# Order of loads, activation tables and caps at the start of a two-layer gated attention and mixture-of-experts kernel

## What was changed

Five things are reordered, and one function is computed in another way.

- SP issues `cond` ahead of `vec`, and the first batch of `side` ahead of `x`.
- POOL sets `inner` and the ends of `decay_t` first instead of last.
- ACT starts with the table that has exp and ln. Sigmoid of the sum of `cond` is made as 1 / (1 + exp(-s)): DVE caps s from below at -80, ACT takes exp, DVE adds 1 and takes the reciprocal. These are three more instructions on DVE.
- Sigmoid of x moves on ACT behind `inverse(0)` and the second `spread_decay`, in two parts (batch 0, then the rest), with a table load ahead and one behind.
- The caps of k for batches 1 to 3 move on DVE from ahead of the first scan to behind `numerator`, and their exponential on ACT from ahead of `inverse(0)` to behind the sigmoid of x.

```diff
         @block.sync
+            eng.dma_start(cond[:, :, :], A["cond"].rearrange("(o b) t -> o b t", o=1).broadcast_to([P, B, TD])).then_inc(sem("cond_in"), 16)
             eng.dma_start(vec[:, :], A["vec"]).then_inc(sem("vec_in"), 16)
-            eng.dma_start(cond[:, :, :], A["cond"].rearrange("(o b) t -> o b t", o=1).broadcast_to([P, B, TD])).then_inc(sem("cond_in"), 16)
+            eng.dma_start(side[:, :, 0:T], A["side"][:, :, 0:T]).then_inc(sem("side_in"), 16)
             eng.dma_start(x[:, :, :], A["x"]).then_inc(sem("x_in"), 16)
-            eng.dma_start(side[:, :, 0:T], A["side"][:, :, 0:T]).then_inc(sem("side_in"), 16)
...
         @block.scalar
-            eng.wait_ge(sem("tf_sum"), 1)
-            eng.activation(tf[:, :], tf[:, :], ACT.Sigmoid).then_inc(sem("tf_made"), 1)
-            eng.wait_ge(sem("x_in"), 16)
-            eng.activation(sig[:, :, :], x[:, :, :], ACT.Sigmoid).then_inc(sem("sig_made"), 1)
             eng.preload_act_table_set("natural_log_exp_and_others")
...
+            eng.wait_ge(sem("tf_sum"), 2)
+            eng.activation(tf[:, :], tf[:, :], ACT.Exp, scale=-1.0).then_inc(sem("tf_made"), 1)
             eng.wait_ge(sem("k_capped"), 1)
...
             bonus_exp(0, 0, 0, 0)
+            inverse(0)
+            spread_decay(0, 1, 1, 1)
+            eng.wait_ge(sem("x_in"), 16)
+            eng.activation(sig[:, :, tok(0)], x[:, :, tok(0)], ACT.Sigmoid).then_inc(sem("sig_made"), 1)
+            eng.activation(sig[:, :, T:], x[:, :, T:], ACT.Sigmoid).then_inc(sem("sig_made"), 1)
+            eng.preload_act_table_set("natural_log_exp_and_others")
             eng.wait_ge(sem("k_capped"), 2)
             eng.activation(ek[:, 0, 1:, :, :], ek[:, 1, 1:, :, :], ACT.Exp).then_inc(sem("k_exp"), 1)
-            inverse(0)
-            spread_decay(0, 1, 1, 1)
...
         @block.vector
             eng.tensor_reduce(tf[:, :], cond[:, :, :], AX.X, ALU.add).then_inc(sem("tf_sum"), 1)
+            eng.wait_ge(sem("tf_sum"), 1)
+            eng.tensor_scalar(tf[:, :], tf[:, :], -80.0, None, ALU.max).then_inc(sem("tf_sum"), 1)
...
             eng.wait_ge(sem("tf_made"), 1)
+            eng.tensor_scalar(tf[:, :], tf[:, :], 1.0, None, ALU.add).then_inc(sem("tf_parts"), 1)
+            eng.wait_ge(sem("tf_parts"), 1)
+            eng.reciprocal(tf[:, :], tf[:, :]).then_inc(sem("tf_parts"), 1)
+            eng.wait_ge(sem("tf_parts"), 2)
...
-            eng.wait_ge(sem("side_rest_in"), 16)
-            eng.tensor_scalar(ek[:, 1, 1:, :, :], by_batch(side), 30.0, None, ALU.min).then_inc(sem("k_capped"), 1)
             eng.wait_ge(sem("k_exp"), 1)
             scan_forward(0, 0, 0, 0, 0)
...
             numerator(0, 0, 0)
+            eng.wait_ge(sem("side_rest_in"), 16)
+            eng.tensor_scalar(ek[:, 1, 1:, :, :], by_batch(side), 30.0, None, ALU.min).then_inc(sem("k_capped"), 1)
             refine(0)
             gate(0, 0, "sig_made", 1)
```

More of the change, by code:

```diff
@@ L343, in _ @@
         def _(eng):
+            eng.memset(inner[:, 1:T], 1.0).then_inc(sem("inner_made"), 1)
+            eng.memset(inner[:, 0:1], 0.0).then_inc(sem("inner_made"), 1)
+            eng.memset(decay_t[:, :, NC * T:NC * T + 1], 0.0).then_inc(sem("inner_made"), 1)
             eng.memset(v_sb[:, :, :, :, :], 0.0).then_inc(sem("v_zeroed"), 1)
@@ L355, in _ @@
             eng.memset(x8m[:, 0, :], 0.0).then_inc(sem("zeros_made"), 1)
-            eng.memset(inner[:, 1:T], 1.0).then_inc(sem("inner_made"), 1)
-            eng.memset(inner[:, 0:1], 0.0).then_inc(sem("inner_made"), 1)
-            eng.memset(decay_t[:, :, NC * T:NC * T + 1], 0.0).then_inc(sem("inner_made"), 1)
             eng.wait_ge(sem("amax_w"), 1)
@@ L1053, in _ @@
             eng.wait_ge(sem("ew_made"), 2)
-            eng.wait_ge(sem("tf_parts"), 2)
+            eng.wait_ge(sem("tf_parts"), 4)
             eng.tensor_tensor(decay[:, :, :], dw[:, :].rearrange("p (n o) -> p n o", o=1).broadcast_to([P, CONDS * NC, B]),
@@ L1207, in condition_input @@
                 next_input(L, b, n, ngate)
-            condition_input(0, 0, 1, 1, 2, "sig_made", 1)
+            condition_input(0, 0, 1, 1, 2, "sig_made", 2)
             def condition(L, b):
@@ L1428, in attention @@
                                 if i == 2 * L and bb:
-                                    gate(bb, n, *(("sig_made", 1), ("sig_8", bb + 1))[L])
+                                    gate(bb, n, *(("sig_made", 2), ("sig_8", bb + 1))[L])
                                     next_input(L, bb, n, bb + 1 if L == 0 else B + bb - 1)
```

## The computation

```
tf    = sigmoid(sum(cond, -1))                       # one number a batch
decay = exp(-exp(w)) * (0.5 + 0.5 * tf)
ek, ekv = exp(min(k, 30)), exp(min(k, 30)) * v       # k = v = side
forward and backward scans over positions: a = a * decay + ekv_t ; b = b * decay + ek_t
euk   = exp(min(u + k, 30))
num   = nf + nb - ekv + euk * v ;  den = df + db - ek + euk
out   = sigmoid(r) * num / max(den, 1e-8) * (0.8 + 0.2 * tf)      # r = x
x = x + attention0(out) ; x = x + scaled_fp8_matmul(out')
x = x + attention1(out'') ; x = x + mixture_of_experts(out''')
```

## Where the time went without the edit

| | before |
|---|---|
| median of 3 runs | 617.4 us (616.84 to 619.31) |
| profiled execution, its own time | 619.11 us |
| span of the profile | 617.2 us |
| DVE busy | 493.8 us (80%) |
| PE busy | 484.3 us (78%) |
| ACT busy | 336.0 us (54%) |
| POOL busy | 216.6 us (35%) |
| chain that ended last | DVE 49%, PE 29%, issue 12%, ACT 4%, DMA 2% of the span |
| mean granted TensorE clock | 0.938 of full |

### One profiled run, no edit

The page is one execution under the profiler, slowest core; times in us unless marked ns, Lnnn a source line. Parts: engine busy times, 40 slices in busy tenths (PEclk is TensorE's granted clock), DMA queues, the critical chain, the costliest instruction groups (busy, mean ns, idle before and its releaser), DMA issues.

```text
span 617.2 us, 13234 instructions
## 1 busy us (share of the span) xinstructions
PE 484.3 (78%) x4916; PEld 398.8 (65%) x4916; DVE 493.8 (80%) x963; ACT 336.0 (54%) x663; POOL 216.6 (35%) x165
## 2 busy tenths in 40 slices
PE   0158889898836888998779779899999999999930
PEld 0146667676624666767556435789999999999930
DVE  2997999999977799999936560499999999999910
ACT  4244565655646556575343321376767677777720
POOL 3000000000000000000070767128888888888881
PEclk9988999999976999999798789999999999999965
DMA  8999920000000000000020552747978778779323
GB/s 293 283 239 235 243 83 2 2 2 1 3 1 1 1 2 2 3 2 1 2 98 21 173 195 101 246 161 194 245 194 228 192 216 215 216 206 232 35 21 68
DMA packets 56720, 71.89 MB, mean 116 GB/s; under 512 B 11777, under 2 KB 45036, under 8 KB 56544
## 3 DMA queue, kind: packets, MB, share of 16 engines
q1 hardware_dynamic: 40272, 57.35, 32.1%
q0 software_dynamic: 16400, 13.87, 11.3%
HBM read 42.09 MB, written 37.04 MB: 128 GB/s over the span
## 4 chain that ended last, share of the span: by engine, by line
DVE 49%; PE 29%; issue 12%; ACT 4%; DMA 2%; POOL 1%; DVEq 1%; POOLq 0%; SPq 0%; ACTq 0%
DVE negmax L1226 9%; PE S L761 4%; DVE wgu_s L1497 3%; PE S L948 3%; PE S L792 3%; DVE xgT L1516 3%; DVE both L1094 3%; DVE fwd L1082 3%; PE PJ L711 3%; DVE sg L1525 3%; PE S L779 3%; DVE ek L1522 3%; DVE hidden_s L1531 3%; PE PJ L754 3%; DVE wgu_s L1499 2%
## 5 line engine op out<-in xcount | busy, mean ns | idle before, releaser
L1006 PE MATMUL S<-xgT,wgu_s 128*128 128x384 f32 x576 | 107.9, 339 | 8.2 <-DVE sg L1525 7.4
L1006 PEld LDWEIGHTS S<-xgT,wgu_s 128*128 128x128 f32 x576 | 98.8, 188 | 14.6 <-issue 14.6
L374 POOL DMA_INDIRECT xe_rows<-x_tok,slot_i x48 | 47.3, 986 | 157.5 <-issue 142.3
L385 POOL DMA_INDIRECT out<-sig,y_token x48 | 81.1, 1690 | 38.6 <-ACT sig L665 23.7
L385 POOL DMA_INDIRECT odd_out<-sig,y_token x48 | 81.1, 1689 | 14.6 <-issue 14.3
L463 ACT ACTIVATE prob<-S 128x1536 f32<-128x1536 f32 x32 | 46.4, 1451 | 53.8 <-PE S L761 53.2
L1226 DVE TENSOR_REDUCE negmax<-S 128x4 f32<-128x512 f32 x64 | 58.2, 952 | 16.0 <-PE S L761 16.0
L792 PE MATMUL S<-q_sb,k_sb 32*128 32x128 f32 (+1 forms) x512 | 37.5, 364 | 28.6 <-DVE negmax L1226 28.6
L365 POOL PARTITION_ALL_REDUCE amax_x<-amax_x x1 | 0.7, 742 | 151.5 <-DVE amax_x L1216 151.5
L792 PEld LDWEIGHTS S<-q_sb,k_sb 32*128 32x128 f32 x512 | 24.3, 194 | 38.0 <-DVE negmax L1226 36.3
L1021 PE MATMUL PJ<-wd_s,hidden_s 128*128 128x256 f32 x320 | 43.6, 283 | 1.9 <-ACT sig L665 1.9
(11 more groups left out here) (212 smaller groups left out, 1068.7 us busy)
## 6 DMA issues: line engine op xcount, KB each, us to landing
xe_rows<-x8m SPq DMA_DIRECT2D x4, 3468.0 KB, 38.6
ratio<-xe_rows SPq DMA_DIRECT2D x32, 433.5 KB, 3.7
ek<-in_wgu SPq DMA_DIRECT2D x32, 384.0 KB, 4.5
x8m<-in_wd SPq DMA_DIRECT2D x32, 256.0 KB, 5.4
x<-in_x SPq DMA_DIRECT2D x1, 1024.0 KB, 7.0
odd_out<-x8m SPq DMA_DIRECT2D x1, 1024.0 KB, 27.1
out<-side SPq DMA_DIRECT2D x8, 128.0 KB, 5.5
out<-odd_out POOLq DMA_DIRECT2D x1, 1024.0 KB, 7.9
```

The lines of the kernel that those rows point to most:

```text
L374: eng.indirect_dma_start(xe_rows, bass.IndirectOffsetOnAxis(slot_i[:, t, k:k + 1], 0), x_tok[:, t, :], None, bounds_check=ROWS - 1, oob_is ...
L385: eng.indirect_dma_start((out, odd_out)[j % 2], bass.IndirectOffsetOnAxis(y_token[:, j, t:t + 1], 0), ye_sb[:, j % 2, t, :], None, bounds_ ...
L1006: ins = eng.matmul(S[:, m, 0:CAP], fast(wgu_s[:, j % 2, a, k, m * P:(m + 1) * P]), fast(xgT[:, j % 2, b, k, :]), start=n == 0, stop=n == N ...
```

## On the chip

The edit saved 1.0% of the run time.

The changed kernel takes 611.79 us (median of 4 runs, 611.17 to 613.45) against 618.36 us for the kernel before (median of 4 runs, 616.84 to 619.81): ratio 0.9898, 95% interval 0.9863 to 0.9933, so faster by 1.0%. Forecast were 612.4 us and a gain of 5.0. The medians lie 6.6 us apart, but the four runs of the kernel before alone spread over 3.0 us. The two profiled executions lie 5.7 us apart, by their spans (611.6 us against 617.2) and by their own times (613.45 against 619.11).

A forecast was written before the change was run, and what follows sets the result against it. The prediction took PE's 28.1 us wait for `cst`, DVE's batch 0 output, as the bound. `decay` starting 5.0 us earlier, other edits worth 0 before `cst`, gave 617.4 - 5.0 = 612.4 us; range 610.2 to 614.2, upper end widened to 615.5.

The forecast's parts named there:

- the one number D: Start of `decay` on DVE: 12.37 us before, forecast 7.37, carrying the whole gain of 5.0 us.
- the two starts: What sets the start of `decay`: ACT's `dw`, forecast at 6.0, and DVE's chain behind `side`'s first batch, forecast at 7.37.
- the prediction's rival with S as before: Loads do not come sooner: `side`'s first batch still lands at 9.33, gain 1.9 us, 615.5 us; chance 0.12.
- S: Landing of the first batch of `side`: 9.33 us before, forecast 6.2, bounds 3.6 and 11.3.
- The cap of batch 0: First DVE step once `side`'s first batch lands; starts at once, next instruction 0.36 us after the landing, as before.
- The three more instructions on DVE: Max, add and reciprocal for sigmoid of the `cond` sum: max 0.23 us, add to reciprocal 0.23, reciprocal 0.25.
- The caps moved late: DVE's caps of batches 1 to 3 behind `numerator`: same 1.67 us paid ahead of `cst`, so worth 0 before it.
- Sigmoid and tables: ACT's moved sigmoid of x with two table loads at 1.28 us each; the following exponential ends at 22.0.
- The cover: ACT's late exponential of k, done at 22.0, ahead of DVE's 128x1536 product wanted at 22.9: 0.9 us, the thinnest.
- the rival with a dearer switch: Table switches on ACT cost over 1.28 us, so k's late exponential holds DVE's product; at twice that, 614.1 us; chance 0.03.
- POOL's order: POOL's `inner` put first on its list; in its old place it would have been there in time too.
- The clock: TensorE's low-clock stretches, each costing up to 3.4 us, may shift; one more makes 615.8 us; chance 0.06.

The follow-up runs named there:

- The first two experiments: Kernel before with only the new order of four loads: 1.0021 of before, 619.21 us; changed kernel with the old load order: 0.9972, 616.12 us.
- the two more loads: Changed kernel with two more table loads on ACT (sigmoid's set and back) behind the one following sigmoid of x: 0.9937 of before, 614.16 us.
- The experiment: Changed kernel with the caps of batches 1 to 3 back on DVE ahead of the first scan: 0.9977 of before, 616.55 us.
- another profile: Changed kernel with POOL's large constant tiles set only after the first denominator: 0.9902 of before, median 611.55 us, profiled span 606.9 us.

## Review

### Why the prediction was right

**The bound and the one number D: right.** The prediction put the whole gain into the start of `decay` and said that it would be carried on unchanged. It was: 5.69 at `decay`, 5.68 at the product, 5.69 at the maxima, 5.7 in the span. The first two experiments show the two starts apart: everything but the loads gives 1.95 (the prediction's rival with S as before had 1.9), the loads alone lose 1.0. That the gain is carried on is true of the change as a whole, and hangs on the moved cap (below).

**S: right in kind, 1.27 us too late.** I put the landing of the first batch of `side` at 6.2, and it was 4.93. `cond` was taken with its 4.7 us from issue to landing, and needed 3.1. The step that failed is that the 4.7 was read as `cond`'s own, and not as `cond` with x's transfer directly behind it. The range's lower bound, 3.6, held. From `cond` to `side` it then took 1.0 us where I had 0.7.

**The cap of batch 0: missed, 0.64 us the other way.** It was priced as part of the 0.36 us between S and the add. It met POOL's constant tiles, which were over when it ran before. The two misses together: 1.27 - 0.64 = 0.63; the small steps behind the cap took 0.75 where I had 0.81, and that makes up the 0.69 by which `decay` came before the forecast 7.37. So the gain of the beginning was forecast 0.7 too small, and it is luck that it was not more, since the hold by POOL ate half of what the early `side` brought. The forecast of the median was helped once more: it stood on 617.4 us for the kernel before, which measured 618.36 with the next run, and so 612.4 lies 0.6 above the 611.79 although the medians moved by 6.6 and not 5.0.

**The three more instructions on DVE: right.** Add and reciprocal lie on the path as forecast (`decay` 0.75 behind the add), the max beside the loads.

**The caps moved late: priced at 0, and wrong.** "This edit alone is worth 0 before `cst`" counts only its 1.67 us of work. At its old place it would have waited for data: in the prediction's own numbers the scan was wanted at 9.11 and the rest of `side` there at 11.3. The experiment shows 4.3 us at the first maxima: 3.5 by the late start of the cap, and 0.8 from the lost cover on ACT. The sum was not hurt, as the change has the edit; the reason given for it was. "Gain 5.0 us, all from D" is wrong in the same way: with the cap in its old place the same start of `decay`, 6.68, leaves a gain of 1.39.

**Sigmoid and tables: right.** The cover was forecast at 0.9 and is 0.90; a switch costs 1.28 to 1.29 us, as the two more loads show (1.64 of waiting for 2.58 more), and the rival with a dearer switch is refuted.

**POOL's order: right at 0.**

**The clock: right as a risk.** It did not differ between the two profiles, and another profile, with its low stretches elsewhere, took 4.4 us less for the same work behind the beginning.

### What to carry to other kernels

When several chains hold one start, an edit to one of them can be worth little or less than nothing (here everything but the loads 1.95, the loads alone -1.0, everything but the moved caps on DVE 1.39) and all together much (5.69): price them together, and ask of each edit what it would have waited for in its old place once the others are in. A small transfer's time to landing is not its own when a large one is issued right behind it; put the small inputs of the first chain first and the megabyte behind them. When work is pulled forward, look at what other engines do in the new time slot: constant tiles on POOL, harmless before, held a DVE instruction for 0.64 us. And a difference of spans counts only as far as the clock's low stretches lie alike in both.

### What was not expected of the hardware

- A 128x512 fp32 `tensor_scalar` on DVE that meets POOL's row of constant tiles ends 0.27 to 0.28 us behind the last tile of the row, whenever it starts: started at 4.94 it took 1.07, at 5.27 (with two more tables) 0.74, and with POOL's row 0.9 longer 1.82; with POOL idle 0.43. The last tile need not be a large one: with POOL's list as before the large one ends at 5.42, three small ones end at 5.75, and the cap, started at 4.72, ends at 6.02. It lets tiles pass that POOL starts after it.
- A `tensor_scalar` on POOL held a `tensor_tensor` with two inputs on DVE for 3.65 instead of 0.67 us.
- The same cap costs 1.67 us as one instruction over three batches (128x1536) and 1.01 as three instructions of 128x512.
- The broadcast `cond` (128 KB) landed 2.9 to 3.4 us behind its issue with `side` behind it and 4.4 to 4.7 with x behind it, one profile for each kernel.
